# A recommender tower on one core: the opening's loads on one queue, lookups between pair banks, a half of layer 1 between the last ones, and a wait of VectorE

## The chip, the cores and the metric

The kernel runs on one core of a Trainium2 chip. The metric is the device time of one execution in microseconds (us), the median of three runs: 596.13 before (595.21 to 596.71). Engines: PE is TensorE, with PEld for its weight loads; DVE is VectorE, ACT is ScalarE, POOL is GpSimd, SP is SyncE, which issues transfers only.

## The reference, cut to what matters

2048 samples have 27 ids each. An id picks a row of 128 values from its feature's table (1,000, 1,250, 12,500 or 125,000 rows). All pairwise dot products of a sample's 27 rows, with 16 dense values, go through three layers:

```python
e = jnp.stack([tbl_0[ids[:, 0]], ..., tbl_26[ids[:, 26]]], axis=1)          # 2048 x 27 x 128
xactions = jnp.einsum('bfd,bgd->bfg', e, e)
z = xactions[:, tril_i, tril_j]                                             # 351 pairs
h = jnp.concatenate([z, dense_ctx], axis=1)                                 # 367 columns
h = jnp.maximum(h @ W_top1 + b_top1, 0.0)                                   # 512
h = jnp.maximum(h @ W_top2 + b_top2, 0.0)                                   # 256
y = h @ W_top3
```

## The kernel before, in words

The batch is cut into 8 groups of 256 samples, a group into two tiles of 128. For each group every sample's 27 rows are brought, transposed, into `et` (128 values x 256 samples x 27 features), in two ways.

*Cold features* (16 or 17 with large tables): POOL gathers 128 rows of one feature and one tile with an indirect DMA (line 474). PE transposes up to four of them into one PSUM bank, a "cold fill" (line 496), and ACT copies the bank into `et` (line 640). The buffers `rows` hold one group; POOL gathers for the next group when the same fill of the group before has been transposed (it waits for `cold_full`).

*Hot features* (10 or 11 with small tables, kept in SBUF): the lookup is a matmul of the table with a one-hot matrix. In the opening each table is loaded by SP (line 421), ACT makes its rounded part `table_hi` (line 633), DVE subtracts it for the rest `table_lo` (line 740). For a lookup, SP or ACT loads the ids, copied to all partitions (line 399); DVE makes them local to a partition (line 750) and compares them with the chunk number (line 765: one one-hot for each chunk of 128 rows, 8 or 10 chunks to a table), into a ring of 20. PE multiplies with `table_hi` (line 513) and `table_lo` (line 514), two matmuls for each chunk. Two tables share a bank, a "hot fill". ACT copies it (line 652). Fills are called (g, j) here, with g the group: (1, 1) is the second hot fill of group 1.

PSUM has a ring of four banks for fills. Fills (1, 0) and (1, 1) lie in the two banks of layer 1 and 2 instead, and are copied only after the pairs of group 0 (`is_early`), since `et` is still being read.

*Pairs* (line 529): a group's samples go through 4 banks of 64 samples, one product of 26 x 26 each; the trace shows each of these 64 matmuls, and each one of the layers, as two. Banks 0 and 1 need the group's hot fills and tile 0, banks 2 and 3 need tile 1. DVE and ACT copy the four strips of a bank (line 413), some each (`strips_of`), and SP moves 15 pieces of them with DMAs (`complete_zt`, lines 368 and 372; POOL shares this in the last group). Then come layer 1 (line 542), 2 (line 560) and 3 (line 577), for the last group in halves (lines 552, 569, 585).

The order is one list, `STEPS`, from `order()` (line 76). Each engine walks it and issues its own part in that order; semaphores do the rest. So a step that is moved in the list is moved on every engine.

## Time and profile before

| | before |
|---|---|
| median of three runs | 596.13 us (595.21 to 596.71) |
| the profiled execution's own time | 596.71 us |
| its span | 594.9 us |
| PE busy | 425.6 us, 6340 matmuls |
| PEld busy | 373.7 us |
| DVE busy | 265.8 us |
| ACT busy | 229.5 us |
| POOL busy | 273.8 us |
| read from HBM | 36.53 MB, 61 GB/s over the span |

No engine is busy all the time, and the shares are means over stages with different limits: loads and table making (to about 48 us), then one group after the other in about 70 us each, then a tail without gathers. How long a step waits is to be read in its own stage.

### The profile page before, as it was taken

The page shows a single profiled execution, that of the slowest core. Times are in us where ns is not written, and L with a number is a line of the kernel's source. Part 1 is how long each engine was busy: PE and PEld are TensorE (multiplying, and loading weights), DVE is VectorE, ACT ScalarE, POOL GpSimd, SP SyncE. Part 2 cuts the span into 40 slices and gives each one's busy share as a digit, 9 for nine tenths or more (in the row PEclk, how much of TensorE's full clock was granted, in tenths as well). Part 3 has the DMA queues.
Part 4 walks back from the last instruction along what each step waited for, and adds up shares of the span by engine and source line. Part 5 has one row for each costly group of instructions (what it writes and reads, how often), then busy time and mean ns, then how long its engine had stood idle before and what let it go on. Part 6 is the DMA issues. An engine that isn't in the chain of part 4 may idle for free.

```text
span 594.9 us, 15124 instructions
## 1 busy us (share of the span) xinstructions
PE 425.6 (72%) x6340; PEld 373.7 (63%) x6340; DVE 265.8 (45%) x1056; ACT 229.5 (39%) x500; POOL 273.8 (46%) x283
## 2 busy tenths in 40 slices
PE   2683163593958967779387897579785795668988
PEld 2672052592847955669266794369764794568967
DVE  4994041181514932347123572157532482346660
ACT  2660023252432714237043451337243270426673
POOL 6787715346153473515535164552735346450022
PEclk9987566596867987779586896789967898888999
DMA  8852203114111141111311132110311113110000
GB/s 300 274 169 73 53 20 107 32 48 121 34 41 45 26 127 41 41 39 41 84 37 41 33 98 56 45 54 11 118 40 41 47 32 111 29 36 13 9 9 5
DMA packets 20675, 38.39 MB, mean 65 GB/s; under 512 B 7040, under 2 KB 9536, under 8 KB 20608
## 3 DMA queue, kind: packets, MB, share of 16 engines
q0 software_dynamic: 8800, 17.12, 10.9%
q1 hardware_dynamic: 9824, 17.42, 9.2%
q10 hardware_dynamic: 1984, 2.89, 1.6%
q8 instruction: 50, 0.82, 0.6%
q14 instruction: 17, 0.14, 0.1%
HBM read 36.53 MB, written 0.01 MB: 61 GB/s over the span
## 4 chain that ended last, share of the span: by engine, by line
PE 66%; issue 26%; DVE 5%; ACT 1%; DMA 1%; SPq 0%; DVEq 0%; ACTq 0%
PE fill_ps L513 16%; PE fill_ps L514 15%; PE pair_ps L529 12%; PE mlp_ps L542 10%; PE fill_ps L496 6%; PE mlp_ps L560 4%; DVE one_hot L765 3%; DVE table_lo L740 1%; DMA work<-tbl_d 1%; PE mlp_ps L513 1%; PE fill_ps L552 1%; PE mlp_ps L514 1%; PE mlp_ps L577 1%; ACT et L640 0%; ACT hot_ids L413 0%
## 5 line engine op out<-in xcount | busy, mean ns | idle before, releaser
L474 POOL DMA_INDIRECT rows<-tbl_d,ids_sb x260 | 265.4, 1021 | 269.0 <-PE fill_ps L496 194.0
L765 DVE TENSOR_SCALAR one_hot<-hot_ids 128x256 fp32r<-128x256 f32 x780 | 179.8, 295 | 160.3 <-remote 82.5
L513 PE MATMUL fill_ps<-one_hot,table_hi 128*128 128x256 f32 x748 | 198.7, 302 | 31.1 <-issue 17.2
L514 PE MATMUL fill_ps<-one_hot,table_lo 128*128 128x256 f32 x748 | 193.5, 295 | 5.6 <-issue 5.6
L513 PEld LDWEIGHTS fill_ps<-one_hot,table_hi 128*128 128x128 f32 x748 | 152.4, 204 | 31.8 <-issue 30.9
L514 PEld LDWEIGHTS fill_ps<-one_hot,table_lo 128*128 128x128 f32 x748 | 152.5, 204 | 11.0 <-issue 10.7
L529 PE MATMUL pair_ps<-et 128*26 128x26 f32 x4096 | 76.7, 201 | 107.2 <-issue 103.4
L529 PEld LDWEIGHTS pair_ps<-et 128*26 128x26 f32 x4096 | 57.4, 114 | 130.1 <-issue 123.5
L413 ACT COPY work<-pair_ps 26x112 f32<-26x112 f32 (+1 forms) x280 | 66.5, 237 | 186.2 <-PE pair_ps L529 183.2
L413 DVE COPY work<-pair_ps 26x112 f32<-26x112 f32 (+1 forms) x168 | 43.3, 258 | 136.3 <-PE pair_ps L529 134.1
L652 ACT COPY et<-fill_ps 128x512 f32<-128x512 f32 (+1 forms) x44 | 49.2, 1157 | 115.0 <-remote 81.4
L640 ACT COPY et<-fill_ps 128x512 f32<-128x512 f32 (+1 forms) x68 | 74.2, 1217 | 10.0 <-PE fill_ps L496 4.6
L542 PE MATMUL mlp_ps<-work,w_sb 128*128 128x256 f32 x168 | 60.2, 502 | 20.0 <-issue 19.3
L542 PEld LDWEIGHTS mlp_ps<-work,w_sb 128*128 128x128 f32 x168 | 41.4, 254 | 36.1 <-issue 29.3
L496 PE MATMUL fill_ps<-ident,rows 128*128 128x128 f32 x260 | 41.1, 309 | 3.3 <-ACT et L652 1.2
L496 PEld LDWEIGHTS fill_ps<-ident,rows 128*128 128x128 f32 x260 | 33.9, 160 | 4.4 <-issue 2.5
L560 PE MATMUL mlp_ps<-work,w_sb 128*128 128x256 f32 x112 | 29.9, 415 | 0.2 <-ACT work L658 0.2
L560 PEld LDWEIGHTS mlp_ps<-work,w_sb 128*128 128x128 f32 x112 | 23.2, 219 | 3.7 <-ACT work L658 0.6
L372 POOL DMA_DIRECT2D hot_ids<-hot_ids x14 | 7.1, 515 | 39.9 <-DVE hot_ids L413 39.9
L750 DVE TENSOR_SCALAR hot_ids<-hot_ids,first_row 128x512 f32<-128x512 int32 (+1 forms) x54 | 22.9, 436 | 4.4 <-DMA hot_ids<-ids_hot_d 4.4
L658 ACT ACTIVATE work<-mlp_ps,vectors 128x256 f32<-128x256 f32 x28 | 11.7, 471 | 22.0 <-PE mlp_ps L542 22.0
L633 ACT CAST table_hi<-work 128x1280 fp32r<-128x1280 f32 (+1 forms) x9 | 10.6, 1177 | 8.1 <-DMA work<-tbl_d 7.7
(41 smaller groups left out, 121.2 us busy)
## 6 DMA issues: line engine op xcount, KB each, us to landing
hot_ids<-ids_hot_d SPq DMA_DIRECT2D x34, 256.0 KB
rows<-tbl_d,ids_sb POOLq DMA_INDIRECT x260
work<-tbl_d SPq DMA_DIRECT2D x5, 640.0 KB
work<-tbl_d SPq DMA_DIRECT2D x4, 512.0 KB
hot_ids<-ids_hot_d ACTq DMA_DIRECT2D x6, 256.0 KB
w_sb<-w_d ACTq DMA_DIRECT2D x5, 256.0 KB
hot_ids<-ids_hot_d SPq DMA_DIRECT2D x6, 128.0 KB
w_sb<-tbl_d SPq DMA_DIRECT2D x1, 640.0 KB
```

Of the source, the lines that this page charges most:

```text
L413: last = copy(homes_of_pairs[g][STRIP * q:STRIP * q + PAIR_COLS, place(q + 1)[1]:, at:at + BANK_ROWS], frm[:, q::STRIPS, :])
L474: nc.gpsimd.indirect_dma_start(out=rows[:, t, c, :], out_offset=None, in_=tables[f], in_offset=bass.IndirectOffsetOnAxis(ap=ids_sb[:, tile ...
L496: last = nc.tensor.transpose(bank[:, c * P:(c + 1) * P], rows[:, t, c0 + c, :], ident[:, :])
L513: nc.tensor.matmul(to, table_hi[:, CHUNK_AT[k] + c, :], hot, start=(c == 0), stop=False)
L514: last = nc.tensor.matmul(to, table_lo[:, CHUNK_AT[k] + c, :], hot, start=False, stop=(c == CHUNKS_OF[k] - 1))
L529: last = nc.tensor.matmul(pair_ps[bank % 2][32 * s:32 * s + PAIR_COLS, r * PAIR_COLS:(r + 1) * PAIR_COLS], et[:, row, 0:FEATURES - 1], et[ ...
L542: last = nc.tensor.matmul(mlp_psum(m), w1_sb[:, c, m * P:(m + 1) * P], zt[g][:, c, :], start=(c == 0), stop=(c == CHUNKS - 1))
L560: last = nc.tensor.matmul(mlp_ps[m][:, 0:COLS], w2_sb[:, c, m * P:(m + 1) * P], h1[:, c, :], start=(c == 0), stop=(c == K2 - 1))
L640: nc.scalar.copy(et[:, t * P:(t + 1) * P, c0:c0 + n].rearrange("p r f -> p f r"), fill_psum(step)[:, 0:n * P].rearrange("p (f r) -> p f r" ...
L652: nc.scalar.copy(et[:, :, slot:slot + n].rearrange("p r f -> p f r"), fill_psum(step)[:, 0:n * COLS].rearrange("p (f r) -> p f r", f=n)).t ...
L750: nc.vector.tensor_scalar(ids.bitcast(F32), ids, first_row[:, n:n + 1], None, ALU.subtract).then_inc(hot_ids_local, 1)
L765: last = nc.vector.tensor_scalar(one_hot[:, (first + c - c0) % ONE_HOT_RING, :], ids, float(c), None, ALU.is_equal)
```

## The change

Four edits. In the opening, the first six loads of hot ids move from ACT's queue to SP's, each behind a table, and the rest of the cold ids go behind the fourth table instead of the third. In group 0, hot fill (1, 1) goes ahead of pair bank 2 and fill (1, 2) ahead of bank 3; fill (1, 2) becomes an early one, and DVE takes three of bank 1's strips. In the last group, pair bank 0 goes ahead of tile 1's transposes, and layer 1 runs in two halves, between banks 1 and 2 and between banks 2 and 3. DVE waits for its own one-hots before it makes the next fill's ids local. Beside that the hot features stand in `et` in reverse order, with the same work.

```diff
...
 N_HOT = [10, 11, 11, 10, 11, 11, 11, 11]
 MOST_HOT, LEAST_HOT = max(N_HOT), min(N_HOT)
 HOT = sorted(range(FEATURES), key=lambda f: (VOCAB[f], f))[:MOST_HOT]
-COLD = [f for f in range(FEATURES) if f not in HOT] + HOT[LEAST_HOT:]
-ORDER = COLD + HOT[:LEAST_HOT]
+ORDER = [f for f in range(FEATURES) if f not in HOT] + HOT[::-1]
+COLD = ORDER[:FEATURES - LEAST_HOT]
 MOST_COLD = FEATURES - LEAST_HOT
 CHUNKS_OF = [-(-VOCAB[f] // P) for f in HOT]
 CHUNK_AT = [sum(CHUNKS_OF[:k]) for k in range(MOST_HOT)]
...
             continue
         if b == 0:
             steps += [hot[0]] + first_cold[:2] + [("pairs", b, 1)] + first_cold[2:]
-            steps += [("pairs", b, 2), hot[1], ("pairs", b, 3)]
+            steps += [hot[1], ("pairs", b, 2), hot[2], ("pairs", b, 3)]
         else:
-            steps += [hot[0], ("layer3", b - 1), ("pairs", b, 2), hot[1], ("pairs", b, 3)]
-        steps += [hot[2]] + cold[0][:2] + [hot[3]] + cold[0][2:4] + hot[4:] + cold[0][4:]
+            steps += [hot[0], ("layer3", b - 1), ("pairs", b, 2), hot[1], ("pairs", b, 3), hot[2]]
+        steps += cold[0][:2] + [hot[3]] + cold[0][2:4] + hot[4:] + cold[0][4:]
         layer1 = [("layer1", b, m) for m in range(HIDDEN1 // P)]
         if g < LAST:
             steps += layer1 + [("pairs", g, 0)] + cold[1][:2] + [("layer2", b, 0)]
             steps += [("pairs", g, 1)] + cold[1][2:] + [("layer2", b, 1)]
         else:
-            steps += cold[1]
-            for bank in range(PAIR_BANKS):
-                steps += [("pairs", g, bank), layer1[bank]]
-            steps += [("layer2", b, 0), ("layer2", b, 1)]
+            steps += [("pairs", g, 0)] + cold[1] + [("pairs", g, 1)] + layer1[:2]
+            steps += [("pairs", g, 2)] + layer1[2:] + [("pairs", g, 3), ("layer2", b, 0), ("layer2", b, 1)]
     return steps
...
 def is_early(step):
-    return step[0] == "hot" and step[1] > 0 and step[2] < 2
+    return step[0] == "hot" and step[1] > 0 and step[2] < (3 if step[1] == 1 else 2)
 def emptying():
...
     if g == LAST:
         shares = {"dve": (3, 2, 2, 2), "act": (1, 2, 2, 2)}
+    elif g == 0:
+        shares = {"dve": (2, 3, 0, 2), "act": (2, 1, STRIPS, 2)}
     else:
         shares = {"dve": (2, 2, 0, 2), "act": (2, 2, STRIPS, 2)}
     n = shares[engine][bank]
...
                 sp.dma_start(raw[k % RAW_SLOTS][:, 0:CHUNKS_OF[k] * DIM],
                              tables[HOT[k]].rearrange("(p c) d -> p (c d)", p=P)).then_inc(raw_in[k % RAW_SLOTS], 16)
+
+            fills = list(HOT_FILL)
             sp.dma_start(ids_sb[:, 0:FEATURES], ids[:, 0:FEATURES]).then_inc(first_ids_in, 16)
-            for k in range(3):
+            for k in range(MOST_HOT):
                 load_table(k)
-            sp.dma_start(ids_sb[:, FEATURES:], ids[:, FEATURES:]).then_inc(ids_in, 16)
-            for k in range(3, MOST_HOT):
-                load_table(k)
+                if k == 3:
+                    sp.dma_start(ids_sb[:, FEATURES:], ids[:, FEATURES:]).then_inc(ids_in, 16)
+                if k % 2 == 0:
+                    load_hot_ids(sp, fills[k // 2])
             def store(g):
                 sp.wait_ge(y_done, g + (GROUP_TILES if g == LAST else 1))
                 sp.dma_start(out[0:1, g * COLS:(g + 1) * COLS], y_row[0:1, :]).then_inc(stored, 16)
-            fills = list(HOT_FILL)
             for step in STEPS:
                 if step[0] == "hot" and HOT_FILL[step] + IDS_RING < len(fills):
...
                     if all(N_HOT[i] <= k for i in range(g)):
                         pe.wait_ge(hi_made, k + 1)
                         pe.wait_ge(lo_made, k + 1)
-                    to = bank[:, (k - k0) * COLS:(k - k0 + 1) * COLS]
+                    to = bank[:, (k0 + n - 1 - k) * COLS:(k0 + n - k) * COLS]
                     for half, (c0, c1) in enumerate(halves(k)):
                         part, first = PARTS[step, k, half]
                         pe.wait_ge(hot_made, part + 1)
...
         @block.scalar
         def _(act):
-            for step in list(HOT_FILL)[:IDS_RING]:
-                load_hot_ids(act, step)
-
             def load_weights(step):
                 if step[0] == "cold" and step[1:3] == (0, 1) and step[3] < CHUNKS:
                     c = step[3]
...
             def move_hot(step):
                 _, g, j = step
                 k0, n = hot_fills(g)[j]
-                slot = ORDER.index(HOT[k0])
+                slot = ORDER.index(HOT[k0 + n - 1])
                 if j == 0:
                     wait_count(act, pair_full, g * PAIR_BANKS)
...
             for step in STEPS:
                 if step[0] == "hot":
                     if step[1] == 0:
-                        for k in range(2 * step[2] + 4, min(2 * step[2] + 6, MOST_HOT)):
+                        for k in range(2 * step[2] + 4, MOST_HOT if step[2] == len(hot_fills(0)) - 1 else min(2 * step[2] + 6, MOST_HOT)):
                             make_high(k)
                     if is_early(step):
                         early.append(step)
+                        load_weights(step)
                         continue
                     move_hot(step)
                     load_weights(step)
...
             def make_low(k):
-                c0, c1 = CHUNK_AT[k], CHUNK_AT[k] + CHUNKS_OF[k]
                 dve.wait_ge(raw_in[k % RAW_SLOTS], 16 * (k // RAW_SLOTS + 1))
                 dve.wait_ge(hi_made, k + 1)
-                nc.vector.tensor_tensor(table_lo[:, c0:c1, :], raw_table(k), table_hi[:, c0:c1, :].bitcast(F32),
+                at = slice(CHUNK_AT[k], CHUNK_AT[k] + CHUNKS_OF[k])
+                nc.vector.tensor_tensor(table_lo[:, at, :], raw_table(k), table_hi[:, at, :].bitcast(F32),
                                         ALU.subtract).then_inc(lo_made, 1)
             def localise_ids(step):
...
                     for k in tables_of(following):
                         make_one_hots(following, k)
                         if k == tables_of(following)[0] and following in NEXT_HOT:
+                            dve.wait_ge(hot_made, PARTS[following, k, 1][0] + 1)
                             localise_ids(NEXT_HOT[following])
                 elif step[0] == "pairs":
                     _, g, bank = step
```

On PE, from the last transposes of tile 1 in group 0 on; `mlp_ps1` is fill (1, 1), `fill_ps3` with one-hots is fill (1, 2), `pair_ps0` and `pair_ps1` are banks 2 and 3, the last rows are group 1's first transposes. Before:

```order
L496 MATMUL fill_ps2<-ident,rows 128x128
L529 MATMUL pair_ps0<-et 26x26 x64
L513 MATMUL mlp_ps1<-one_hot,table_hi 128x256
...
L529 MATMUL pair_ps1<-et 26x26 x64
L513 MATMUL fill_ps3<-one_hot,table_hi 128x256
...
L496 MATMUL fill_ps0<-ident,rows 128x128 x4
L496 MATMUL fill_ps1<-ident,rows 128x128 x4
```

Now the same place reads:

```order
L498 MATMUL fill_ps2<-ident,rows 128x128
L515 MATMUL mlp_ps1<-one_hot,table_hi 128x256
...
L531 MATMUL pair_ps0<-et 26x26 x64
L515 MATMUL fill_ps3<-one_hot,table_hi 128x256
...
L531 MATMUL pair_ps1<-et 26x26 x64
L498 MATMUL fill_ps0<-ident,rows 128x128 x4
L498 MATMUL fill_ps1<-ident,rows 128x128 x4
```

Each fill has moved ahead of the bank that it followed; the number of matmuls is the same.

On PE again, the last group behind its last hot fill; `mlp_ps0<-work,w1_sb` and `mlp_ps1<-work,w1_sb` are layer 1 of the group before, in quarters of three. Before:

```order
L529 MATMUL pair_ps0<-et 26x26 x64
L542 MATMUL mlp_ps0<-work,w1_sb 128x256 x3
L529 MATMUL pair_ps1<-et 26x26 x64
L542 MATMUL mlp_ps0<-work,w1_sb 128x256 x3
L529 MATMUL pair_ps0<-et 26x26 x64
L542 MATMUL mlp_ps1<-work,w1_sb 128x256 x3
L529 MATMUL pair_ps1<-et 26x26 x64
L542 MATMUL mlp_ps1<-work,w1_sb 128x256 x3
L560 MATMUL mlp_ps0<-work,w2_sb 128x256 x4
```

Now, from tile 1's last transposes, which stand behind bank 0 (not shown):

```order
L498 MATMUL fill_ps3<-ident,rows 128x128 x4
L531 MATMUL pair_ps1<-et 26x26 x64
L544 MATMUL mlp_ps0<-work,w1_sb 128x256 x6
L531 MATMUL pair_ps0<-et 26x26 x64
L544 MATMUL mlp_ps1<-work,w1_sb 128x256 x6
L531 MATMUL pair_ps1<-et 26x26 x64
L562 MATMUL mlp_ps0<-work,w2_sb 128x256 x4
```

The fourth quarter of layer 1 has moved ahead of the last bank, and two quarters stand together.

On SP, the opening's transfers; `tbl_3` to `tbl_24` are the first five hot tables. Before:

```order
L424 DMA ids_sb<-ids_d 128x27
L421 DMA work<-tbl_3_d 128x1024
L421 DMA work<-tbl_5_d 128x1024
L421 DMA work<-tbl_17_d 128x1024
L427 DMA ids_sb<-ids_d 128x405
L421 DMA w1_sb<-tbl_21_d 128x1024
L421 DMA work<-tbl_24_d 128x1024 [waits lo_made]
```

Now:

```order
L426 DMA ids_sb<-ids_d 128x27
L421 DMA work<-tbl_3_d 128x1024
L399 DMA hot_ids<-ids_hot_d 128x512
L421 DMA work<-tbl_5_d 128x1024
L421 DMA work<-tbl_17_d 128x1024
L399 DMA hot_ids<-ids_hot_d 128x512
L421 DMA w1_sb<-tbl_21_d 128x1024
L430 DMA ids_sb<-ids_d 128x405
L421 DMA work<-tbl_24_d 128x1024 [waits lo_made]
```

The id loads of the first two fills have come into SP's row; the other four stand behind later tables.

## Rows read from the trace of the kernel before

**Rows 1.** The page's chain that ended last, shares of the span by engine.

```profile
PE 66%; issue 26%; DVE 5%; ACT 1%; DMA 1%; SPq 0%; DVEq 0%; ACTq 0%
```

**Rows 2.** Waits: engine and line, what it waited for, total us, times, longest.

```profile
PE pair_ps L529 <- issue: 103.4, 138, 2.6
...
PE fill_ps L513 <- DVE one_hot L765: 13.9, 4, 11.0
```

**Rows 3.** POOL in order of time, 0 to 150: start, us, count [idle before].

```profile
4.91 1.16 POOL L474 DMA_INDIRECT rows<-tbl_d,ids_sb  x1 [3.28 <-DMA ids_sb<-ids_d]
...
25.56 2.17 POOL L474 DMA_INDIRECT rows<-tbl_d,ids_sb  x1 [0.30 <-issue]
...
75.51 0.94 POOL L474 DMA_INDIRECT rows<-tbl_d,ids_sb  x1 [0.30 <-issue]
...
101.51 0.94 POOL L474 DMA_INDIRECT rows<-tbl_d,ids_sb  x1 [3.83 <-PE fill_ps L496]
...
110.27 0.94 POOL L474 DMA_INDIRECT rows<-tbl_d,ids_sb  x1 [0.30 <-issue]
125.57 1.80 POOL L474 DMA_INDIRECT rows<-tbl_d,ids_sb  x1 [14.36 <-PE fill_ps L496]
```

**Rows 4.** PE in order of time, 48 to 126.

```profile
48.08 0.57 PE L529 MATMUL pair_ps<-et 128*26 128x26 f32 x45 [1.26 <-ACT et L652]
...
80.52 0.57 PE L529 MATMUL pair_ps<-et 128*26 128x26 f32 x27 [0.50 <-issue]
...
104.72 0.75 PE L529 MATMUL pair_ps<-et 128*26 128x26 f32 x43 [2.41 <-ACT et L640]
...
112.89 0.99 PE L529 MATMUL pair_ps<-et 128*26 128x26 f32 x63 [1.14 <-issue]
113.81 0.58 PE L513 MATMUL mlp_ps<-one_hot,table_hi 128*128 128x256 f32 x1
...
119.09 1.27 PE L529 MATMUL pair_ps<-et 128*26 128x26 f32 x128
...
124.70 1.03 PE L496 MATMUL fill_ps<-ident,rows 128*128 128x128 f32 x8
```

**Rows 5.** ACT in order of time, 0 to 165.

```profile
0.74 3.44 ACTq L399 DMA_DIRECT2D hot_ids<-ids_hot_d  x6
...
120.42 1.99 ACT L413 COPY work<-pair_ps 26x112 f32<-26x112 f32 x8 [2.54 <-PE pair_ps L529]
122.43 2.32 ACT L652 COPY et<-mlp_ps 128x512 f32<-128x512 f32 x2
```

**Rows 6.** DVE in order of time, a subtraction and two pieces of one-hots.

```profile
25.43 1.49 DVE L740 TENSOR_TENSOR table_lo<-work,table_hi 128x1280 fp32r<-128x1280 f32 x1
...
551.59 0.92 DVE L765 TENSOR_SCALAR one_hot<-hot_ids 128x256 fp32r<-128x256 f32 x3
...
553.84 0.69 DVE L765 TENSOR_SCALAR one_hot<-hot_ids 128x256 fp32r<-128x256 f32 x3
```

**Rows 7.** PE in order of time, the last group and the tail.

```profile
562.75 1.91 PE L496 MATMUL fill_ps<-ident,rows 128*128 128x128 f32 x16
...
565.78 1.56 PE L542 MATMUL mlp_ps<-work,w_sb 128*128 128x256 f32 x6
...
568.84 0.60 PE L529 MATMUL pair_ps<-et 128*26 128x26 f32 x48 [0.70 <-issue]
...
572.41 0.65 PE L529 MATMUL pair_ps<-et 128*26 128x26 f32 x55 [0.74 <-issue]
...
576.25 0.70 PE L529 MATMUL pair_ps<-et 128*26 128x26 f32 x61 [0.96 <-issue]
...
585.55 2.94 PE L552 MATMUL fill_ps<-hot_ids,w_sb 128*128 128x128 f32 x24
```

**Rows 8.** ACT and SP in order of time, the tail.

```profile
562.95 0.68 ACT L652 COPY et<-fill_ps 128x256 f32<-128x256 f32 x1 [1.18 <-PE fill_ps L514]
...
579.19 5.17 SPq L372 DMA_DIRECT2D hot_ids<-hot_ids  x7
```

## The prediction

> **What bounds the kernel now.** I read the chain of waits first. Two thirds of it is TensorE (PE), and a quarter is "issue", time in which PE waited for nothing that the profile shows [rows 1]. So the question is what that quarter is. The view of waits puts 103.4 us of it, in 138 pieces, ahead of the pair products of line 529, while PE waited only 13.9 us, four times, for VectorE's one-hots [rows 2]. Then I read GpSimd (POOL) and PE in order of time, side by side. POOL issues gathers in stretches: 50 of them from 4.91 to 76.45 us (75.51 + 0.94), eight from 101.51 to 111.21, and a new stretch at 125.57 [rows 3]. PE's first pair bank starts at 48.08, does 45 of its 128 matmuls in 0.57 us, and its last 27 only from 80.52 [rows 4]. The bank that starts at 104.72 crawls in the same way until 112.89, where its last 63 go in 0.99 us [rows 4]. A bank with no gathers beside it takes 1.27 us for all 128 [rows 4]. So a pair bank beside gathers makes hardly any progress until about 4.1 us (80.52 against 76.45) or 1.7 us (112.89 against 111.21) after the last gather. Each later stretch of gathers starts when PE has done the transposes that free the row buffers, as at 125.57, just after the transposes of 124.70 [rows 3, 4]. The body of the kernel is therefore a sequence: transposes, a stretch of gathers of fixed length, release of PE. What moves a transpose earlier moves everything behind it, and what only fills a crawl is free.
>
> **The sum's base.** The profiled execution's span is 594.9 us and its time 596.71, so 1.8 lies around the span. It is the highest of three runs; the median is 596.13, 0.58 below it. The terms are differences and hold for both.
>
> **Lookups between group 0's pair banks.** In before, PE goes from the pair bank released at 112.89 (done at 113.88) to fill (1,1) from 113.81 to 119.09, bank 3 from 119.09 to 120.36, fill (1,2) until 124.70, and then the transposes that free buffers for group 2 [rows 4]. Now fill (1,1) stands ahead of bank 2. PE waited there 2.41 us for ScalarE's copies, and stood in the crawl after it until 112.89 [rows 4]. The fill's 32 matmuls took 5.28 us outside a crawl; from the end of the transposes (104.72 - 2.41 = 102.3) they are done by about 108, which leaves bank 2 five of the crawl's microseconds in place of eight. So I let bank 2 end at 113.9, as now. Behind it then stand fill (1,2) and bank 3 only. Fill (1,2) has 36 matmuls and took 4.34 (120.36 to 124.70), 0.12 each; the fill after a release ran slower (5.28 for 32, which is 1.4 above 0.12 each), and that 1.4 now falls on fill (1,2): 5.8. So the transposes start at 113.9 + 5.8 + 1.2 = 120.9, not at 124.7: **3.8 less**.
>
> What is late next is ScalarE. After bank 3 it copies two strips (1.99), fills (1,0) and (1,1) (2.32 for two), and only then fill (1,2) [rows 5], whose PSUM bank PE wants again three fills later: 120.9 + 2.0 + 2.3 + 1.2 = 126.4. PE gets there after 8 transposes (1.03) and 40 matmuls (4.8), at 126.7, so it just fits; the two fills behind that wait for copies of 1.2 each, about 1 us in all. Most of that lies ahead of the next crawl, so I charge 0.3: **-3.5**, with ends of -4.7 (bank 2 finishes within the crawl, 0.9 more) and -1.5 (all of ScalarE's lateness and one more microsecond in the crawl stay). The loads of w2 are now issued ahead of bank 3's copies, on a ScalarE that waits there anyway: nothing. VectorE takes three strips of bank 1 instead of two and makes the one-hots of fill (1,3) ahead of bank 3's strips; bank 3's strips are wanted by layer 1 only, far behind the next stretch of gathers: nothing.
>
> **The opening.** ScalarE's six id loads (3.44 us of issuing, [rows 5]) go to SP's queue, behind the first tables. VectorE's subtractions and one-hots then start earlier, by at most those 3.4 us. That is hidden: it only lets the first bank start before 48.08, and this bank is released by the gathers, at 80.52. If that cover were gone the opening would gain up to 3.4. What can move the release is POOL's start: its first gather waits 3.28 us for the first ids, whose load competes with ScalarE's six [rows 3]. Between 0 and 3.28 of that can go. I take 1.0, nearer to 0, since a load's own latency remains. On the other side, gathers that meet a subtraction get longer: the one at 25.56 took 2.17, where 75.51's took 0.94, beside a subtraction that began at 25.43 and took 1.49 [rows 3, 6]. All eleven subtractions stay inside the first stretch, but they meet other gathers; that can shift its end by 1.5 either way. **-1.0**, ends -3.5 and +1.5.
>
> **VectorE waits at local ids.** 41 fills (groups 1 to 7 have 41 with a successor) get a wait for VectorE's own one-hots ahead of the subtraction that makes the next ids local. Behind it in VectorE's queue stand the second table's one-hots, for which PE waits. Three one-hots across such a wait took 0.92, three without took 0.69 [rows 6]: 0.23 each, 9.4 us of VectorE time in all. VectorE works up to 20 one-hots ahead and PE waited for it four times, so most is hidden by PE's own lookups and by the crawls: I take one wait in ten as seen, **+1.0**, ends 0 and 9.4.
> The Trainium skill, VectorE: DVE Perf Modes, "The DRAIN you can't avoid", has eight copies take the same time with a semaphore after each as with one at the end, so that the semaphore costs nothing extra. The rows above differ from it: 0.92 against 0.69. By the rule this term is 0 and the sum 1.0 lower; the measured rows decide.
>
> **The last group.** Before, fill (7,5) ends, 16 transposes run from 562.75 (1.91), and four banks and four quarters of layer 1 (1.56 each, their ends lying over the next bank, so 1.5) alternate, with gaps of 0.70, 0.74 and 0.96 inside banks 1 to 3; bank 3 ends at 576.95 [rows 7]. 127 or 128 matmuls lie between gaps (48 + 6 + 73, then 55 + 6 + 67, from the counts behind each gap), and the gaps end 3.57 and 3.84 us apart: PE gets at most one such portion in about 3.6 us. Now bank 0 comes first; it must wait for ScalarE's copy of fill (7,5), 562.95 + 0.68 [rows 8], so it starts at 563.75 and ends at 564.95; transposes to 566.8; bank 1, held in the middle until 568.84 as before, ends at 569.3; two quarters to 572.2; bank 2 to 573.4, without a gap since its portion has had 3.6 us; two quarters to 576.4; bank 3 to 577.6. That is 0.65 later than 576.95, although two gaps go: a quarter of layer 1 has moved ahead of bank 3, and PE waits 1.0 for the copy. What follows hangs on bank 3: its strips are moved, SP issues the last block of pair copies (579.19, 5.17 us), and line 552's second half starts at 585.55 [rows 7, 8]. **+0.6**, ends -0.5 (the middle gap goes too) and +1.8 (all three gaps stay: 2.4 - 0.7 more, less what waits overlap).
> The Trainium skill, Runtime: NRT & Kernel Launch, "Instruction fetch mechanics", says that instructions are fetched in blocks of 256 ahead of use, and that crossing a block is mostly hidden. The spacing of the gaps agrees with the block (128 matmuls with their weight loads), the cost does not: up to 0.96. If crossings were hidden, the gaps would belong to the banks and stay: the end of +1.8.
>
> **Sum.** -3.5 - 1.0 + 1.0 + 0.6 = -2.9: 593.8 against the profiled 596.71, **593.2** against the median.
>
> **Rivals.**
> - *VectorE's waits decide (slower).* Place: the runs of three lookup fills in each group, where VectorE needs about as long for a table as PE. For it: PE takes a table of ten in 2.4 us (20 matmuls at 0.12), VectorE in 2.3 (0.69 for three) before any wait. Against it: four waits only [rows 2]. Price 9.4 in place of 1.0: 601.6. It decides once 25 of the 41 waits are seen (5.7 us, which eats the gain and 1.8).
> - *The gain is given back.* Group 1's lookups crawl anyway, and the 3.8 won ahead of the stretch are lost to ScalarE's copies and to lookups that had run before the crawl and now don't. Then -1.0 + 1.0 + 0.6 and nothing from group 0: 596.7.
> - *The crawl is shorter than the gathers say.* If PE's progress in a crawl depends on what runs beside it, the earlier first bank and the lookups (VectorE busy beside them) pass on the opening's 2 to 3 us and the 0.9 of bank 2: about 589.5. For it: the first release came 4.1 after the last gather, the second 1.7. Against: in both, PE was let go after the gathers, not before.
>
> **How the numbers follow.** Forecast 0.50 (own range 591.0 to 595.3), VectorE's waits 0.13, given back 0.20, shorter crawl 0.17. A measurement of this kernel can tell about 0.3%, 1.8 us, from no change. Faster: 0.44 of the forecast and the shorter crawl, 0.61. Same: 0.06 of the forecast and most of "given back", 0.24. Slower: 0.15. The range runs from 589.0 to 598.0: it holds the forecast, "given back" and most of the shorter crawl, and leaves out the full price of the waits.
>
> **What would show it.** Right: the first stretch of gathers ends near 75.5 and the first bank is released after it, although it started by 47; group 2's gathers start 4 to 5 us before 125.57; bank 3 of the last group ends about as long after fill (7,5) as now, plus 0.6; PE's waits for one-hots stay under 16 us. Wrong: the first bank ending well before the gathers, bank 2 ending after 115, the group 2 gathers no earlier than 124, or waits for one-hots above 20 us.

## The result and the profile after

The changed kernel takes 566.95 us (median of 12 runs, 560.45 to 573.65), the kernel before 595.03 (586.76 to 601.77) beside it: a ratio of 0.954, 95% interval 0.949 to 0.959. I had forecast 593.2 with 0.61 on faster: the sign was right, the size off by a factor of ten, and the time outside the range. Ratios here take the runs within 1.5% of the fastest of their kernel (in e2 below these are three of eleven), against the kernel before on the same chip at the same time; its median ran from 583 to 600 between sessions, so the ratios are what to compare, not the us of different sessions.

The profiled execution of after has a span of 563.4 against 594.9: 31.5 less. PE is busy 417.3 instead of 425.6 (8.3 less), so 23.2 of it was idle time of PE. Where that idle time went is seen in the page's costliest groups, layer 1 first (busy, mean ns | idle before, what ended most of it):

```profile
L542 PE MATMUL mlp_ps<-work,w_sb 128*128 128x256 f32 x168 | 60.2, 502 | 20.0 <-issue 19.3
```
```profile
L544 PE MATMUL mlp_ps<-work,w_sb 128*128 128x256 f32 x168 | 40.5, 383 | 5.2 <-issue 5.0
```

The first is before, the second after. The same 168 matmuls lose 19.7 us of busy time and 14.8 of idle time, although the change doesn't touch layer 1 outside the last group. The chain and the waits of after answer to [rows 1, 2]: "issue" fell from 26% to 23%, the wait ahead of the pair products from 103.4 to 80.4, and GpSimd has a new wait of 13.8 us, six times, "remote" (for a signal whose sender the profile doesn't show; before had one, of 0.4):

```profile
PE 66%; issue 23%; DVE 3%; another core or an unknown queue 3%; ACT 2%; DMA 2%; SPq 1%; DVEq 0%
...
POOL rows L476 <- PE fill_ps L498: 158.7, 21, 15.4
...
PE pair_ps L531 <- issue: 80.4, 111, 1.9
...
POOL rows L476 <- remote: 13.8, 6, 2.8
```

These six are the key. In each group GpSimd gathers for tile 0, then for tile 1. Before, in order of time, tile 0's gathers of one group run as one stretch of 17 from 200.00; tile 1's begin at 231.76:

```profile
200.00 1.80 POOL L474 DMA_INDIRECT rows<-tbl_d,ids_sb  x1 [15.40 <-PE fill_ps L496]
...
204.76 1.61 POOL L474 DMA_INDIRECT rows<-tbl_d,ids_sb  x1 [0.30 <-issue]
...
221.88 1.02 POOL L474 DMA_INDIRECT rows<-tbl_d,ids_sb  x1 [0.30 <-issue]
231.76 0.94 POOL L474 DMA_INDIRECT rows<-tbl_d,ids_sb  x1 [8.86 <-PE fill_ps L496]
```

After, the same stretch starts at 187.16, breaks for 2.10 us behind the eighth gather, and tile 1's begin at 215.07: 27.9 us later, where before it was 31.8.

```profile
187.16 0.94 POOL L476 DMA_INDIRECT rows<-tbl_d,ids_sb  x1 [14.70 <-PE fill_ps L498]
...
196.08 0.95 POOL L476 DMA_INDIRECT rows<-tbl_d,ids_sb  x1 [0.31 <-issue]
199.12 0.95 POOL L476 DMA_INDIRECT rows<-tbl_d,ids_sb  x1 [2.10 <-remote]
...
215.07 0.94 POOL L476 DMA_INDIRECT rows<-tbl_d,ids_sb  x1 [4.61 <-PE fill_ps L498]
```

PE in the stretch before runs freely until 211.5, then does the last lookups and layer 1 in small pieces until the gathers are over, and the rest of layer 1 (the last row) at a lower clock. The windows say the same (length; busy us and count of PE, PEld, DVE, ACT and POOL; granted clock; DMA share; GB/s): from 211.6 to 223.9 PE does 25 matmuls in 12.3 us, and then runs with a granted clock of 0.52, the 1.2 GHz level for nearly all of the stretch:

```profile
215.33 1.02 PE L542 MATMUL mlp_ps<-work,w_sb 128*128 128x256 f32 x4 [0.82 <-issue]
...
221.03 1.44 PE L542 MATMUL mlp_ps<-work,w_sb 128*128 128x256 f32 x3 [0.86 <-issue]
223.87 5.84 PE L542 MATMUL mlp_ps<-work,w_sb 128*128 128x256 f32 x12 [1.40 <-issue]
```
```profile
211.60:223.90 12.30, 6.25 (x25) 4.34 (x25) 3.50 (x14) 1.18 (x1) 8.76 (x9) 0.81 0.39 116
223.90:229.60 5.70, 5.44 (x12) 3.42 (x11) 1.80 (x8) 1.26 (x3) 0.00 (x0) 0.52 0.13 40
```

After, PE is held from about 194 to 199 and again from 210 to 213, between them it does 17 matmuls of layer 1 in 4.10 us, 0.24 each (0.49 in the last row of before). The hold shows in signals too: the transposes at 191.95 (1.03 long) are what GpSimd's ninth gather needs, and it starts only at 199.12; ScalarE, after a wait of 8.78 us, copies only at 198.83 a fill whose last matmul began at 191.83:

```profile
191.95 1.03 PE L498 MATMUL fill_ps<-ident,rows 128*128 128x128 f32 x8
...
205.85 4.10 PE L544 MATMUL mlp_ps<-work,w_sb 128*128 128x256 f32 x17
```
```profile
198.83 1.20 ACT L651 COPY et<-fill_ps 128x512 f32<-128x512 f32 x1 [8.78 <-remote]
```

What makes the stretch break? Its first gather takes 1.80 before and 0.94 after. VectorE before, then after, around that instant:

```profile
199.49 0.48 DVE L750 TENSOR_SCALAR hot_ids<-hot_ids,first_row 128x512 f32<-128x512 int32 x1
199.88 5.08 DVE L765 TENSOR_SCALAR one_hot<-hot_ids 128x256 fp32r<-128x256 f32 x20
```
```profile
186.77 0.49 DVE L750 TENSOR_SCALAR hot_ids<-hot_ids,first_row 128x512 f32<-128x512 int32 x1
187.17 5.28 DVE L765 TENSOR_SCALAR one_hot<-hot_ids 128x256 fp32r<-128x256 f32 x20
```

Before, the one-hots begin at 199.88 and the gather at 200.00, 0.12 behind them. After, the new wait has put the local ids and the one-hots a little later, and the gather (187.16) is 0.01 us ahead of them (187.17). My theory from here on: (1) the order of those two decides whether VectorE slows the first gathers; (2) slowed gathers let PE run on, so that the signal for the next eight comes in time and all 16 or 17 follow each other; the rest of that stretch, at full pace, then holds PE (12.3 us here). Unslowed, eight gathers hold PE early, its signal is late, the stretch breaks, and PE gets free in the middle. A part of the break is only that the ninth gather is due sooner, 10.2 us behind the first in place of 11.7; its signal came at 12.0. The Trainium skill, SBUF — State Buffer, "Who interferes with whom", says that issue order decides which of VectorE and GpSimd blocks the other, and the 1.80 and 0.94 agree. The same section says, of who interferes over the memory's ports, that TensorE never waits on anyone; here the rows show PE at 25 matmuls in 12.3 us beside the gathers, whatever it is that holds it, and what the runs below show decides.

The traces of before, e2, e7 and e9 (their edits stand below) have 23 such stretches whose first gather starts 0.11 to 0.18 us behind a one-hot; it took 1.35 to 1.80, and ended 0.81 to 0.83 behind the last one-hot of the run under way (here 200.98 and 201.80). So it waits for the run, not for one one-hot. In after, e1 and e3 to e6 the first gather starts ahead of the run, with it, or at most 0.04 behind (as in the last group), in 33 stretches; it took 0.94 to 1.08, and all of these break. This bears out (1), but for those last few hundredths.

### The profile page after: what moved, and what is told of

Its sections match the earlier page's. It is cut to its first block, busy times and chain, and to the rows that moved or that the text cites. A ratio compares the mean times of both kernels' runs of the same rounds, so it can differ in the third digit from the quotient of the medians.

```text
span 563.4 us, 15164 instructions
## 1 busy us (share of the span) xinstructions
PE 417.3 (74%) x6340; PEld 374.9 (67%) x6340; DVE 272.7 (48%) x1060; ACT 227.6 (40%) x496; POOL 264.9 (47%) x283
## 4 chain that ended last, share of the span: by engine, by line
PE 66%; issue 23%; DVE 3%; another core or an unknown queue 3%; ACT 2%; DMA 2%; SPq 1%; DVEq 0%
PE fill_ps L515 17%; PE fill_ps L516 16%; PE pair_ps L531 12%; PE mlp_ps L544 6%; PE fill_ps L498 6%; PE mlp_ps L562 5%; DVE one_hot L765 2%; ACT et L651 1%; DMA hot_ids<-ids_hot_d 1%; PE mlp_ps L515 1%; PE mlp_ps L516 1%; ACT et L639 1%; DVE table_lo L740 1%; SPq L372 1%
## 5 line engine op out<-in xcount | busy, mean ns | idle before, releaser
L476 POOL DMA_INDIRECT rows<-tbl_d,ids_sb x260 | 256.4, 986 | 244.4 <-PE fill_ps L498 158.7
L515 PE MATMUL fill_ps<-one_hot,table_hi 128*128 128x256 f32 x748 | 209.7, 313 | 38.1 <-issue 25.5
L516 PE MATMUL fill_ps<-one_hot,table_lo 128*128 128x256 f32 x748 | 203.8, 305 | 14.3 <-issue 14.1
L515 PEld LDWEIGHTS fill_ps<-one_hot,table_hi 128*128 128x128 f32 x748 | 160.1, 214 | 43.5 <-issue 42.6
L516 PEld LDWEIGHTS fill_ps<-one_hot,table_lo 128*128 128x128 f32 x748 | 160.4, 214 | 18.4 <-issue 18.3
L531 PE MATMUL pair_ps<-et 128*26 128x26 f32 x4096 | 70.8, 200 | 84.1 <-issue 80.4
L531 PEld LDWEIGHTS pair_ps<-et 128*26 128x26 f32 x4096 | 55.2, 112 | 102.7 <-issue 96.6
L544 PE MATMUL mlp_ps<-work,w_sb 128*128 128x256 f32 x168 | 40.5, 383 | 5.2 <-issue 5.0
L544 PEld LDWEIGHTS mlp_ps<-work,w_sb 128*128 128x128 f32 x168 | 31.0, 189 | 12.3 <-issue 8.6
L562 PE MATMUL mlp_ps<-work,w_sb 128*128 128x256 f32 x112 | 32.0, 439 | 0.0
L562 PEld LDWEIGHTS mlp_ps<-work,w_sb 128*128 128x128 f32 x112 | 24.9, 233 | 3.7
L413 DVE COPY hot_ids<-pair_ps 26x112 f32<-26x112 f32 (+1 forms) x36 | 9.3, 258 | 9.8 <-PE pair_ps L531 9.3
```

What stands on the lines that cost most here:

```text
L413: last = copy(homes_of_pairs[g][STRIP * q:STRIP * q + PAIR_COLS, place(q + 1)[1]:, at:at + BANK_ROWS], frm[:, q::STRIPS, :])
L476: nc.gpsimd.indirect_dma_start(out=rows[:, t, c, :], out_offset=None, in_=tables[f], in_offset=bass.IndirectOffsetOnAxis(ap=ids_sb[:, tile ...
L515: nc.tensor.matmul(to, table_hi[:, CHUNK_AT[k] + c, :], hot, start=(c == 0), stop=False)
L516: last = nc.tensor.matmul(to, table_lo[:, CHUNK_AT[k] + c, :], hot, start=False, stop=(c == CHUNKS_OF[k] - 1))
L531: last = nc.tensor.matmul(pair_ps[bank % 2][32 * s:32 * s + PAIR_COLS, r * PAIR_COLS:(r + 1) * PAIR_COLS], et[:, row, 0:FEATURES - 1], et[ ...
L544: last = nc.tensor.matmul(mlp_psum(m), w1_sb[:, c, m * P:(m + 1) * P], zt[g][:, c, :], start=(c == 0), stop=(c == CHUNKS - 1))
```

## The experiments

Ratios are to the kernel before, with 95% intervals. "Apart" is the median distance between the starts of two gathers in the trace. "Paced" means that GpSimd first writes zeros to a small unused row ahead of each gather; the number is that of the row's elements, and a "tiny fill" is such a write of 8 elements (not a hot or cold fill).

| run | edit | us | ratio | apart, us |
|---|---|---|---|---|
| e1 | before + the wait | 560.72 | 0.960 (0.952 to 0.969) | 1.25 |
| e2 | after without the wait | 579.63 | 0.966 (0.958 to 0.975) | 1.25 |
| e3 | after without group 0's edit | 560.83 | 0.954 (0.943 to 0.965) | 1.25 |
| e4 | after without the reversal | 558.24 | 0.958 (0.950 to 0.967) | 1.25 |
| e5 | before + the wait at one place of six | 567.57 | 0.947 (0.938 to 0.956) | 1.25 |
| e6 | after | 567.68 | 0.945 (0.936 to 0.954) | 1.25 |
| e7 | before + a pause of GpSimd | 584.59 | 0.975 (0.968 to 0.982) | 1.25 |
| e8 | before, gathers paced from group 2 on, 512 | 526.86 | 0.878 (0.870 to 0.886) | 1.74 |
| e9 | before + the wait at the other places | 610.40 | 1.029 (1.020 to 1.037) | 1.25 |
| e10 | after, all paced, 512 | 505.94 | 0.854 (0.847 to 0.862) | 1.79 |
| e11 | before, paced from group 2 on, 128 | 585.95 | 0.988 (0.981 to 0.995) | 1.42 |
| e12 | after, all paced, 256 | 555.98 | 0.937 (0.930 to 0.944) | 1.57 |
| e13 | before, all paced, 512 | 508.90 | 0.854 (0.848 to 0.861) | 1.79 |
| e14 | after without the wait, all paced, 512 | 504.82 | 0.849 (0.841 to 0.857) | 1.79 |
| e15 | after, all paced, three tiny fills | 518.39 | 0.870 (0.864 to 0.876) | 1.62 |
| e16 | after, all paced, 384 | 524.08 | 0.878 (0.866 to 0.889) | 1.68 |
| e17 | the same, four tiny fills | 531.59 | 0.917 (0.908 to 0.926) | 1.78 |
| e18 | the same, five tiny fills | 573.18 | 0.989 (0.980 to 0.997) | 1.93 |

### Which edit it is

**e1, the wait alone in the kernel before.**

```diff
                         if k == tables_of(following)[0] and following in NEXT_HOT:
+                            dve.wait_ge(hot_made, PARTS[following, k, 1][0] + 1)
                             localise_ids(NEXT_HOT[following])
```

> The kernel before with one of the edits alone: VectorE's wait at local ids. Three theories of where the 28 us come from. Theory W (VectorE's wait keeps the gathers of tile 0 from running as one stretch of 16; they split into eight and eight, PE is let go in the middle, about 4 us for each of five groups): about 575, and the starts of tile 1's gathers about 66 us apart. Theory P (the earlier transposes in group 0 shift the phase of everything behind, and the split follows from that): 595 to 600, stretches of 16, starts about 70 us apart. Theory F (the order of the hot features): as P here, 595 to 600.

0.960, stretches of eight (or nine) throughout, tile 1's gathers 63 to 66 us apart (216.7, 282.4, 345.8; before 231.8, 305.7, 374.7). Theory W; P and F fall.

**e2, everything but the wait** (the line above taken out of after).

> The changed kernel without VectorE's wait at local ids. Theory W: the stretches of 16 come back, about 588 (the gain of opening and group 0 stays). Theories P and F: 564 to 567, stretches of eight, about 66 us from group to group.

Neither: its eleven runs lie between 563 and 598, with a median of 579.63, 0.981 of before's 590.75. The profiled one, at 597.85, has stretches of 16 or 17 in five groups and one split stretch (123.0 to 144.8, whose first gather starts beside copies of pair banks, not one-hots). So without the wait the order of the two engines at that instant seems open in this version (the faster runs have no trace here), and a single trace can't stand for it; with the wait the twelve runs of after lie between 560 and 574.

**e3 and e4, without group 0's edit, and without the reversal of the features** (the lines of the diff for each undone).

> The changed kernel with group 0's steps, strips and weight loads in the order of before. Theory P: the phase of before comes back with stretches of 16, 590 to 595. Theories W and F: only group 0's own 3 to 6 us are lost, 570 to 573, and the stretches stay split.

> The changed kernel with the hot features in the order of before. Theory F: 588 to 595 with stretches of 16. Theories W and P: 565 to 568, no difference that can be told.

0.954 and 0.958, both with split stretches: neither carries the gain. In e3 the gathers for tile 1 of group 0 and for group 2 start 37.3 us apart (88.4, 125.7), in e4, where group 0's edit is in, 33.9 (83.4, 117.3).

**e5 and e9, the wait at one place of six, and at the others.** Fill (g, 3) is the one whose tables VectorE handles when tile 0's gathers start.

```diff
                         if k == tables_of(following)[0] and following in NEXT_HOT:
+                            if following[2] == 3:
+                                dve.wait_ge(hot_made, PARTS[following, k, 1][0] + 1)
                             localise_ids(NEXT_HOT[following])
```

> The kernel before with VectorE's wait only ahead of the local ids that are made between the two tables of fill (g, 3), the ones made just as the gathers for tile 0 start: 7 waits of 41. Theory A (what counts is the first gather of that stretch: with the wait VectorE's next one-hot starts after it, without the wait a run of one-hots is under way and the gather takes 1.8 us instead of 0.94, and all that follows is out of step): about 561, first gathers of these stretches 0.94, stretches of eight. Theory B (it is the sum of the pauses that 41 waits leave to GpSimd): 585 to 592, stretches of 16.

> The kernel before with VectorE's wait at all local ids but those between the two tables of fill (g, 3): the other 34 of 41. Theory A (the first gather of tile 0's stretch decides): no gain; the 34 waits cost between 0 and the 7.8 us of VectorE time that they take, so 0 to 1.3% more than before on the same chip, with stretches of 16 whose first gather takes about 1.8. Theory B (the sum of all waits): at least half of the 5%.

In e9 the test reads `!= 3`. There are 40 waits and not 41, as the last fill has no successor: the pages count 7 instructions more than before's in e5, 33 in e9 and 40 in e1. Seven waits bring all of it (0.947, like e6, after itself, with 0.945); the other 33 bring a loss. In e5 the first gather of the stretch takes 0.95 and the break is there, in e9 it takes 1.80 and all 17 follow each other:

```profile
191.75 0.95 POOL L474 DMA_INDIRECT rows<-tbl_d,ids_sb  x1 [14.42 <-PE fill_ps L496]
...
204.42 0.96 POOL L474 DMA_INDIRECT rows<-tbl_d,ids_sb  x1 [2.82 <-remote]
```
```profile
200.07 1.80 POOL L474 DMA_INDIRECT rows<-tbl_d,ids_sb  x1 [15.42 <-PE fill_ps L496]
...
221.33 1.04 POOL L474 DMA_INDIRECT rows<-tbl_d,ids_sb  x1 [0.30 <-issue]
```

Theory A. But the loss of 2.0 to 3.7% in e9 is more than the 1.3% that 33 waits of 0.23 could cost. Its stretch has one slow gather where before has two (1.80 and 1.61), so by the theory PE is held sooner, and it is: from 209.7 on, where in before it was 211.5, with 16 matmuls from 211.6 to 223.9 in place of 25. The hold falls on lookups (from 120 us on PE waits 41.3 us with "issue" ahead of lines 513 and 514, in before 20.4), and layer 1 stands behind it:

```profile
L542 PE MATMUL mlp_ps<-work,w_sb 128*128 128x256 f32 x168 | 47.6, 445 | 3.4 <-issue 3.4
```

So layer 1 alone, from which the reading started, doesn't tell how fast a version is. How much of e9's loss is the waits' own price is not told apart.

This is also what (2) asks for. In the traces of before, after, e1 to e7 and e9, PE's first pause in tile 0's stretches beside one-hots comes 6.4 to 7.9 us behind the first gather where none of the first eight is slowed, 8.6 to 10.4 where one is, and 11.4 to 11.8 where two are. The hold thus sets in some way into a stretch, later when the gathers come slower.

**e6, after again, beside e5.**

> The changed kernel itself, beside the others on their chip, to see what its other edits are worth on top of the wait alone. If opening, group 0 and the last group bring what I forecast of them (3.9 less), 557 beside 561 for the wait alone. If they cost, 563 to 567.

567.68 beside 567.57. All other edits together, beside the seven waits, are worth nothing that these runs can tell (their spreads are 7 to 9 us).

### What the wait does

**e7, a break made by GpSimd, without VectorE's wait.**

```diff
                             pool.wait_ge(cold_full, COLD_FILL[freed] + 1)
+                            if t == 0 and j == 2:
+                                pool.wait_ge(hot_used, parts_through(("hot", g - 1, len(hot_fills(g - 1)) - 1)))
```

> The kernel before with one more wait on GpSimd, none on VectorE: ahead of the third fill's gathers of tile 0 GpSimd waits until TensorE has done the last lookups of the group. Theory C (the gain is the split itself: a stretch of 16 gathers holds TensorE back for 18 us, two of eight for about 4.5 each): 560 to 572, although the first gather of the stretch still takes 1.8. If the split is only a sign of something else that VectorE's wait does: 588 to 596.

0.975: half of the gain, and neither number was met. Layer 1 is released (40.6 us busy, no idle time), with the first gather still at 1.79. But this break lasts longer than needed (28.4 us of GpSimd's waiting, five times), and PE's wait ahead of the pair products grew from 103.4 to 128.2. So a break by itself brings a part of the gain; that a break in the right place and length would bring all was not run.

**e8, the gathers paced.** Ahead of each gather from group 2 on GpSimd fills a small unused row and waits for it:

```diff
                         for c in range(c0, c0 + n):
+                            if g > 1:
+                                nc.gpsimd.memset(idle[:, :], 0.0).then_inc(idled, 1)
+                                paced += 1
+                                pool.wait_ge(idled, paced)
                             f = COLD[c]
```

> The kernel before with a fill of a small unused row on GpSimd, waited for, ahead of each gather from group 2 on, about half a us each. If TensorE is held back because gathers follow each other without a gap, it is let go: under 560. If it is held back for as long as gathers are under way at all, the stretches only get longer, some 40%: 610 or more.

0.878, without any of the change: PE is let go. GpSimd now gathers almost without a stop (32 gathers from 125.2 to 181.3), and PE does its work beside them. So it is not gathers under way that hold PE, but gathers that follow each other 1.25 us apart. Nor is it a lack of instructions: while before's first bank crawls, from 51 to 81 us, the trace has no packet on a DMA queue of kind "instruction", and the bank's last 27 matmuls still go in 0.57 us once it is let go [rows 4].

**e11, e12, e15 and e16, other distances.** The row has 128, 256 or 384 elements, or three fills of 8 stand there; in all but e11 the opening's gathers are paced too (`if True`).

> The kernel before with a quarter of that fill ahead of each gather from group 2 on: about 0.2 us, gathers about 1.4 us apart in place of 1.25, against 1.79 with the whole one. If the gap must only be there, as with the whole one, about 525, or less since VectorE is disturbed less. If the gathers' pace counts in proportion (0.15 of 0.54), 575 to 585. If there is a least gap and this is below it, 590 to 600.

> The changed kernel with half of the fill (256 elements) ahead of every gather, those of the opening too, about 0.3 us, gathers about 1.5 us apart. In proportion, halfway between the changed kernel and the one with the whole fill. If the gap must only be there: as with the whole one, and 5 to 15 us faster since VectorE's one-hots, which the fill slows from 295 to 361 ns, are disturbed less.

> The changed kernel with a fill of 384 elements ahead of every gather, between the 256 that brought 0.937 and the 512 that brought 0.854 of before. If there is a least distance of the gathers below which TensorE is held back, this is on one side of it: 0.93 or 0.84. If the gain goes on in proportion, 0.895.

> The changed kernel paced by three fills of 8 elements, each waited for, in place of one of 512. If it is the time between two gathers that lets TensorE go, whatever GpSimd does in it, the time follows the distance of the gathers: about 0.85 of before where they lie 1.8 us apart. If it is the writing of the fill that does it (GpSimd keeps VectorE or TensorE off something), the gain goes: 0.93 or more. Beside that the one-hots of VectorE, 388 ns in the mean beside the long fill, should come back towards 300 if the fill itself slows them.

Not in proportion. Against the kernel each is built on, 1.42 apart brings 1% (e11), and by the quotient of the ratios 1.57 brings 2% (0.937 to after's 0.954), 1.62 to 1.68 some 8 to 9%, and 1.79 (e10, below) 10%. Most of the step lies between 1.57 and 1.62. The two sides of it come from different fills and sessions (e12, e15). And it is the time between, not how much is written: e15 with tiny fills does as well as e16. The long fill does disturb VectorE, as e10's one-hots (first) against e15's show, 388 ns against 302:

```profile
L772 DVE TENSOR_SCALAR one_hot<-hot_ids 128x256 fp32r<-128x256 f32 x780 | 254.0, 388 | 38.0 <-PE fill_ps L523 24.0
```
```profile
L772 DVE TENSOR_SCALAR one_hot<-hot_ids 128x256 fp32r<-128x256 f32 x780 | 185.9, 302 | 70.6 <-PE fill_ps L523 48.2
```

**e10, e13 and e14, all gathers paced: after, before, and after without the wait.**

> The changed kernel with the fill of an unused row, half a us, ahead of every gather, those of the opening too. If gathers without a gap are what holds TensorE back, in the opening as well, its first pair bank is done by about 55 in place of 79, and the whole takes 495 to 515. If the opening is limited by its loads and by the gathers as such (50 of them at 1.8 are 90 us), 530 to 540.

> The kernel before with the fill of 512 elements ahead of every gather, those of the opening too: beside the changed kernel with the same, which took 0.854 of before. What remains between the two is the change where TensorE isn't held back. If my terms for opening, group 0 and the last group hold there (3.9 less for the change) and VectorE's waits cost 0 to 9.4, this kernel lies between 4 us slower and 5 us faster than the changed one, 502 to 510. If the opening's loads matter once the gathers no longer cover them (3.4 us at most), up to 513.

> The changed kernel with the fill of 512 ahead of every gather, without VectorE's wait at local ids. If the wait is worth its 5% only because it decides whether the gathers follow each other without a gap, it is worth nothing here: within 1% of the changed kernel paced (0.854 of before), or a few us faster by the 9.4 us of VectorE time that it takes. If the wait helps by itself, 520 or more.

0.854, 0.854 and 0.849. Paced, the wait is worth nothing that these runs can tell, and neither is the rest of the change: the wait acts through the pace of the gathers, as a trigger. In e10's opening PE's first bank goes from 54.85 to 58.89 with gathers under way all the while, where before it lasted from 48.08 to 81.1 [rows 4]. GpSimd around that, and e10's chain:

```profile
54.85 0.57 PE L538 MATMUL pair_ps<-et 128*26 128x26 f32 x45 [1.26 <-ACT et L658]
...
58.26 0.63 PE L538 MATMUL pair_ps<-et 128*26 128x26 f32 x32 [0.45 <-issue]
```
```profile
101.53 0.95 POOL L483 DMA_INDIRECT rows<-tbl_d,ids_sb  x1 [0.27 <-POOL idle L479]
102.47 0.57 POOL L479 MEMSET idle<- 1x512 f32 x1
103.31 0.95 POOL L483 DMA_INDIRECT rows<-tbl_d,ids_sb  x1 [0.27 <-POOL idle L479]
```
```profile
PE 41%; DVE 21%; POOL 20%; issue 14%; DMA 1%; SPq 1%; DVEq 0%; ACT 0%
```

**e17 and e18, four and five tiny fills.**

> The changed kernel with four fills of 8 elements ahead of every gather: gathers about 1.75 us apart, VectorE's one-hots at their 302 ns. If the distance alone counts, TensorE is let go as with the fill of 512 (1.79 apart), and without the slower one-hots it takes less than that: 490 to 503. If slower one-hots were part of what let TensorE go, 510 to 518.

> The same with five fills: gathers about 1.88 us apart. 260 of them take 489 us, so GpSimd sets the end: 503 to 512, unless more than 1.75 is needed to let TensorE go; then below the run with four.

Both slower than three, and my distances were too small: the median is 1.78 and 1.93, and counted over all 260 gathers, first to last start, 494 and 536 us (1.91 and 2.07 each). PE is held less than in any other run (its wait ahead of the pair products is 29.5 us in e18), but it now waits for rows. e18's chain and waits:

```profile
POOL 73%; issue 22%; PE 3%; DMA 1%; SPq 1%; DVE 0%
```
```profile
PE fill_ps L505 <- DMA rows<-tbl_d,ids_sb: 122.2, 31, 8.5
```

So GpSimd is the bound there, and of the distances tried the best lies between the two limits, near 1.8. Why four tiny fills put the gathers further apart in the mean than one of 512 was not looked into.

Of the versions run, e10, e13 and e14 are the fastest (0.849 to 0.854, not told apart): 15% under before, and by the quotient of the ratios 10 to 11% under after.

## Why the prediction was wrong

**The step that failed: "VectorE waits at local ids", +1.0, ends 0 and 9.4.** It measured -4% (e1) to -5% (e5), some 24 to 32 us. I priced the wait as time of VectorE and left out that it moves VectorE against GpSimd; the lower end stood at 0 without a reason that excludes a gain. The row for it was there: the gather at 125.57 took 1.80, beside 0.94 for those at 101.51 and 110.27 [rows 3], and I read the same effect in the opening (2.17 beside a subtraction) without asking what the 1.80 did. The rival that the waits decide named the right part with the wrong sign, and that the forecast's own sign came out right is luck: without this term the sum has only the 3.9 us that no run here could tell from nothing. At the 33 places where no stretch starts the waits do harm, more than its 9.4 (e9, 2.0 to 3.7%).

**The premise under it: "transposes, a stretch of gathers of fixed length, release of PE".** Right for tile 1 and in before's opening, wrong for tile 0 (and for after's opening): that stretch is one or two, and its length and what it holds up depend on the pace of its gathers. I read the hold on pair banks only [rows 2], and gave the idle 20.0 us at layer 1 no price. "What only fills a crawl is free" also hid that PE comes out of a long hold at the lower clock level, which is part of the 19.7 us of busy time in layer 1.

Against a price of 0 for the waits themselves, the rule that I had weighed there (the Trainium skill, VectorE: DVE Perf Modes, "The DRAIN you can't avoid"), [rows 6] still speak with 0.92 against 0.69; e9's loss mixes that price with the earlier hold. Neither that 0 nor my 9.4 was the price that mattered.

**Lookups between group 0's pair banks: -3.5, borne out where it stands.** Tile 1's gathers of group 0 to group 2's took 37.6 us before (88.00 to 125.57) and 37.2 and 38.5 in e1 and e5; after it is 34.0 (85.05 to 119.07) and in e4 33.9. The rows that answer to [rows 3, 4]:

```profile
2.83 1.16 POOL L476 DMA_INDIRECT rows<-tbl_d,ids_sb  x1 [1.19 <-DMA ids_sb<-ids_d]
...
52.48 0.95 POOL L476 DMA_INDIRECT rows<-tbl_d,ids_sb  x1 [3.80 <-PE fill_ps L498]
...
74.92 0.94 POOL L476 DMA_INDIRECT rows<-tbl_d,ids_sb  x1 [0.30 <-issue]
85.05 0.94 POOL L476 DMA_INDIRECT rows<-tbl_d,ids_sb  x1 [9.19 <-PE fill_ps L498]
...
119.07 0.94 POOL L476 DMA_INDIRECT rows<-tbl_d,ids_sb  x1 [10.38 <-PE fill_ps L498]
```

That it still is worth 3.5 at the end is not shown: e3 without it and e4 with it, or e5 and e6, don't differ by more than their spread.

**The opening: -1.0, not told from nothing in sum, wrong on the way.** GpSimd starts 2.1 earlier (2.83 for 4.91), the first stretch ends at 75.86 (75.5 was forecast), and the first bank is released 3.3 earlier (77.23 for 80.52). But it had not "started by 47": PE waits 19.9 us with "issue" ahead of its lookups in the first 70 us, beside the earlier gathers (before: 2.4 in the first 50), the first bank starts at 68.89 (in e6, the same kernel, at 82.14), and the stretch itself breaks at 52.48. Over five traces with the new opening (after, e2, e3, e4, e6), tile 1's gathers of group 0 begin between 83.4 and 89.0, 86.8 in the mean; over seven with the old one (before, e1, e5, e7, e8, e9, e11) between 86.5 and 88.2, 87.3 in the mean: 0.5 less, which is little beside the 5.6 by which the five differ.

```profile
68.89 0.57 PE L531 MATMUL pair_ps<-et 128*26 128x26 f32 x45 [1.26 <-ACT et L651]
...
77.23 0.90 PE L531 MATMUL pair_ps<-et 128*26 128x26 f32 x55 [0.50 <-issue]
```

**The last group: +0.6, measured +0.55.** From the end of fill (7,5) to the end of bank 3 it was 14.0 us (562.91 to 576.95 [rows 7]); after it is 14.6 (530.89 to 545.48), with one gap left, where I had put it, and the wait of 0.75 for ScalarE's copy:

```profile
531.64 1.27 PE L531 MATMUL pair_ps<-et 128*26 128x26 f32 x128 [0.75 <-ACT et L651]
...
536.42 0.54 PE L531 MATMUL pair_ps<-et 128*26 128x26 f32 x42 [0.77 <-issue]
...
543.67 1.81 PE L531 MATMUL pair_ps<-et 128*26 128x26 f32 x128
```

**The signs I had named**: the end of the first stretch and of bank 3 came as forecast, group 2's gathers came 6.5 us earlier (4 to 5 were forecast), PE's waits for one-hots fell to 2.8, the first bank's start missed. None of them could show where the 28 us came from, since but for the last group none lay behind group 2.

## What to carry to other kernels

A wait or a delay is not only its own length: ask what other engine starts within a few tenths of a us of it, and whether which comes first decides a longer stretch. Where an engine shows idle time "with nothing that it waits for" beside another engine's stream, space that stream out by a dummy operation before tuning anything else: here that was worth three times the whole change, and it showed what the wait had acted through. A bound of 0 on a side needs a reason as much as the other end does.

## What the runs showed of the hardware that I had not expected

- TensorE, its matmuls and its signals to others alike, is held back by indirect gathers 1.25 us apart, much less by ones 1.8 apart (25 matmuls in 12.3 us, and a kernel at 0.854 of its time); most of the step lies between 1.57 and 1.62 in this kernel. With lookups on PE, the hold sets in 6.4 to 7.9 us behind the first gather of an unslowed stretch. Through what part of the chip stays open: the writing of the gathers' descriptors, the path of PE's signals and the recording of the profile itself, which every run here has beside it, are not told apart.
- A gather alone takes 0.94 to 0.95 us. One that starts 0.11 to 0.18 us behind a one-hot at the head of a stretch ends 0.81 to 0.83 behind the last one-hot of that run, and so takes up to 1.80. The gather of [rows 3, 6] beside a subtraction does the same: it ends at 27.73, the subtraction at 26.92.
- A fill of 1 x 512 on GpSimd (0.57 us) ahead of each gather slows VectorE's one-hots to 388 ns in the mean (e10); with three tiny fills of 1 x 8 it is 302 (e15), with none 297 (after).
